# Two graph layers: the last chunk's fourth block of rows is summed inside that chunk, and second-layer products move into it

## The diff under test

The fourth block of rows of the last chunk is summed in that chunk's first two steps and no longer in the last two of the chunk before; its tails are kept two steps later, and so the last chunk's gates move from steps 0 and 1 to 2 to 4. The normalizations of pairs 0 and 1 move from the last chunk to the third, and the turns, keys and values of pairs 0 and 1 move one to two steps ahead, with the values of pair 1 and the turn of pair 2 now inside the chunk. Of the counts' arithmetic seven small operations leave VectorE and stand as six on GpSimd (`outside`). The last chunk's `add_mix` and `shifts` move into the steps of the second layer's loop, its last step is written out in another order, and in the first chunk some small products come a half to a whole step later.

```diff
+            def outside(k):
+
+                own = slice(CT * k, CT * k + CT)
+                eng.wait_ge(inside_made, 2 * k + 2)
+                eng.tensor_tensor(off_s[:, :], off_1[:, :], inside[:, :, 1], ALU.add).then_inc(off_made, 1)
+                eng.wait_ge(off_made, 4 * k + 1)
+                eng.tensor_scalar(off_0[:, :], off_s[:, :], -1.0, float(N), ALU.mult, ALU.add).then_inc(off_made, 1)
+                eng.wait_ge(off_made, 4 * k + 2)
+                eng.tensor_scalar(mn[:, :], off_0[:, :], 0.0, None, ALU.is_equal).then_inc(off_made, 1)
+                eng.wait_ge(off_made, 4 * k + 3)
+                if k == 0:
+                    eng.wait_ge(bias_kept, 3 + KT)
+                eng.tensor_scalar(mn_c[:, own], mn[:, :], -2.0 * OFF, bv_row[:, D:D + 1], ALU.mult, ALU.add) \
+                   .then_inc(off_ready, 1)
+                eng.tensor_tensor(z_one[:, :], off_1[:, :], mn[:, :], ALU.mult).then_inc(off_made, 1)
+                eng.wait_ge(off_made, 4 * k + 4)
+                eng.tensor_tensor(z_off[:, own], z_one[:, :], off_0[:, :], ALU.add).then_inc(off_ready, 1)
...
-            for i in range(0, NT - CT, 2):
-                inv_new_deviation(i, i + 2)
+            outside(0)
+            for k in range(1, NC):
+                inv_new_deviation(CT * k - CT, CT * k - 2)
+                inv_new_deviation(CT * k - 2, CT * k)
+                if k < LAST:
+                    outside(k)
             eng.wait_ge(scale_1_made, SCALES)
-            for p in range(3):
-                values_low(p)
-            inv_new_deviation(NT - 4, NT - 2)
+            values_low(0)
+            outside(LAST)
+            values_low(1)
+            values_low(2)
             outer_part(0)
-            inv_new_deviation(NT - 2, NT)
             row_sums(0)
-            for p in range(3, NQ):
+            for p in range(3, NQ - 1):
                 outer_part(p - 2)
                 row_sums(p - 2)
                 values_low(p)
-            for p in (NQ - 2, NQ - 1):
-                outer_part(p)
-                row_sums(p)
+                if p in (3, 4):
+                    inv_new_deviation(2 * p + 6, 2 * p + 8)
+            outer_part(NQ - 3)
+            row_sums(NQ - 3)
+            outer_part(NQ - 2)
+            row_sums(NQ - 2)
+            values_low(NQ - 1)
+            outer_part(NQ - 1)
+            row_sums(NQ - 1)
...
             high(1)
+            keep_row(3)
             hd_high(7)
             raw(3)
             high(2)
-            keep_row(3)
...
-                    if k == 0 and q in (4, 5):
-                        keep_z(2 * (q - 4))
-                        keep_z(2 * (q - 4) + 1)
-                    if k == 0 and q == 6:
+                    if k == 0 and q in (4, 6):
+                        keep_z(q - 4)
+                        keep_z(q - 3)
+                    if k == 0 and q == 7:
                         eng.wait_ge(scale_1_made, SCALES)
                         eng.wait_ge(sq_1_made, 3)
                         eng.activation(w_qk16[:, :, 0, :], w_qk[:, :, :], ACT.Copy, scale=w_mul_1[:, 0:1]) \
                            .then_inc(w_1_hi_made, 1)
                         eng.activation(w_v16[:, :, 0, 0:D], w_v[:, :, 0:D], ACT.Copy, scale=w_mul_1[:, 1:2]) \
                            .then_inc(w_1_hi_made, 1)
-                    if q == 1:
+                    if q == (3 if k == LAST else 1):
                         tanh_gates(k)
                     if q == 3:
                         add_half(k)
+                    if k == LAST - 1 and q >= 6:
+                        normalize(q - 6)
                     if k == LAST:
+                        if q == 1:
+                            normalize(2)
                         if q == 2:
-                            normalize(0)
+                            normalize(3)
+                        if q == 3:
+                            h1T_high(0)
                         if q == 4:
-                            normalize(1)
+                            normalize(4)
                         if q == 5:
-                            normalize(2)
-                            normalize(3)
+                            keys_high(0)
+                            h1T_high(1)
                         if q == 6:
-                            h1T_high(0)
-                            normalize(4)
-                        if q == 7:
-                            keys_high(0)
                             normalize(5)
                             values_high(0)
-                            h1T_high(1)
-
-            keys_high(1)
+                            keys_high(1)
+                        if q == 7:
+                            values_high(1)
+                            h1T_high(2)
+
             keep_a(LAST, 0, CT)
-            values_high(1)
-            h1T_high(2)
+            keys_high(2)
             tanh_mix(LAST, 0, 2)
-            keys_high(2)
-            tanh_mix(LAST, 2, CT)
             values_high(2)
             h1T_high(3)
+            tanh_mix(LAST, 2, CT)
             exponents(0, 0)
             exponents(0, 1)
-            for p in range(3, NQ):
+            for p in range(3, NQ - 1):
                 exponents(p - 2, 0)
                 keys_high(p)
                 exponents(p - 2, 1)
                 pT_high(p - 3)
-                if p + 1 < NQ:
-                    h1T_high(p + 1)
+                h1T_high(p + 1)
                 values_high(p)
-                if p in (3, 4):
-                    normalize(p + 3)
+                if p in (4, 5):
+                    normalize(p + 2)
+            exponents(NQ - 3, 0)
+            keys_high(NQ - 1)
+            exponents(NQ - 3, 1)
+            pT_high(NQ - 4)
+            exponents(NQ - 2, 0)
+            exponents(NQ - 2, 1)
+            values_high(NQ - 1)
             pT_high(NQ - 3)
-            for p in (NQ - 2, NQ - 1):
-                exponents(p, 0)
-                exponents(p, 1)
+            exponents(NQ - 1, 0)
+            exponents(NQ - 1, 1)
             pT_high(NQ - 2)
             pT_high(NQ - 1)
...
                 if k == 0:
-                    if q == 0 and place == 0:
+                    if q == 0 and place == 2:
                         query_key()
-                    if q == 0 and place == 2:
+                    if q == 1 and place == 0:
                         bias_products()
                     if q == 2 and place == 0:
                         norm_1()
                     if q == 3 and place == 2:
                         eng.wait_ge(bias_kept, 3 + KT)
                         turn_onehot(1)
-                    if q == 4:
+                    if q == 5:
                         turn_onehot(2 + place // 2)
                 if k == LAST:
+                    if q == 4 and place == 0:
+                        turn_h1(0)
                     if q == 5 and place == 2:
-                        turn_h1(0)
-                    if q == 6 and place == 2:
                         keys(0)
-                    if q == 7 and place == 0:
+                    if q == 6 and place == 0:
+                        turn_h1(1)
                         values(0, 0)
                         values(0, 1)
-                        turn_h1(1)
-                    if q == 7 and place == 2:
+                    if q == 6 and place == 2:
                         keys(1)
+                    if q == 7 and place == 0:
+                        values(1, 0)
+                        values(1, 1)
+                        turn_h1(2)
...
-                        if k < LAST:
-                            for j in range(8 * (q % 2) + 4 * half, 8 * (q % 2) + 4 * half + 4):
+
+                        js = range(8 * (q % 2) + 4 * half, 8 * (q % 2) + 4 * half + 4)
+                        if k < LAST - 1 or k == LAST - 1 and q < 6:
+                            for j in js:
                                 sums(k + 1, q // 2, j)
+                        if k == LAST and q < 2:
+                            for j in js:
+                                sums(LAST, CT - 1, j)
                     if q == 0 and k > 0:
                         attend(k, 0)
                         attend(k, 1)
-            values(1, 0)
-            values(1, 1)
-            turn_h1(2)
             keys(2)
             values(2, 0)
             values(2, 1)
             turn_h1(3)
             scores(0)
             scores(1)
-            for p in range(3, NQ):
+            for p in range(3, NQ - 1):
                 keys(p)
                 values(p, 0)
                 turn_p(p - 3)
                 values(p, 1)
-                if p + 1 < NQ:
-                    turn_h1(p + 1)
+                turn_h1(p + 1)
                 scores(p - 1)
                 gather(p - 3)
+            keys(NQ - 1)
+            turn_p(NQ - 4)
+            values(NQ - 1, 0)
+            scores(NQ - 2)
+            values(NQ - 1, 1)
+            gather(NQ - 4)
+            scores(NQ - 1)
             turn_p(NQ - 3)
```

(87 more changed lines are left out.)

## The computation

```python
# x: 2048 x 256, adj: 2048 x 2048 of 0 and 1, all float32
h = relu(layernorm(x))
# first layer, adj_a = adj_b = adj
attn_a = sigmoid(concat(adj @ h, h) @ Wa.T + ba)
attn_b = sigmoid(concat(adj @ h, h) @ Wb.T + bb)
hs = h @ W_sa
s = (hs @ a_left)[:, None] + (hs @ a_right)[None, :]
e = where(adj != 0, exp(-leaky_relu(s, 0.01)), 0)
x_a = (e / (e.sum(1) + 1e-5)) @ hs
x_b = adj @ (h @ W_gcnb) + b_gcnb
x = x + sigmoid(attn_a * x_a + attn_b * x_b)
# second layer: 32 graphs of 64 nodes, given by ptr
h = relu(layernorm(x))
q, k, v = h @ Wq.T + bq, h @ Wk.T + bk, h @ Wv.T + bv
same = graph_id[:, None] == graph_id[None, :]
a = where(same, q @ k.T / 16, 0)
scores = (a + adj + adj) * where(same, 1, -1e6)
x = x + (softmax(scores) * same) @ v
```

## The kernel as it stood

| | |
|---|---|
| median of 3 runs | 262.67 us |
| the profiled execution, its own time | 260.9 us |
| its span | 259.1 us |
| TensorE busy | 227.5 us (88%) |
| VectorE busy | 191.8 us (74%) |
| ScalarE busy | 158.5 us (61%) |
| GpSimd busy | 37.9 us (15%) |
| mean granted TensorE clock | 0.991 |

### Its profile

The page is one execution under the profiler, slowest core; times in us unless marked ns, Lnnn a source line. Parts: engine busy times, 40 slices in busy tenths (PEclk is TensorE's granted clock), DMA queues, the critical chain, the costliest instruction groups (busy, mean ns, idle before and its releaser), DMA issues.

```text
span 259.1 us, 5318 instructions
## 1 busy us (share of the span) xinstructions
PE 227.5 (88%) x2032; PEld 192.9 (74%) x2032; DVE 191.8 (74%) x481; ACT 158.5 (61%) x303; POOL 37.9 (15%) x77
## 2 busy tenths in 40 slices
PE   0688999998998999999999999999967849599962
PEld 0557887887886888888888888878855747488851
DVE  3589878699695686699963999936993366787864
ACT  3568727896666683946736937439865343577650
POOL 2442400000020000011000011000220112434440
PEclk9999999999999999999999999999997999999999
DMA  6999296029874000840400000000000000011113
GB/s 177 343 389 334 27 393 250 3 77 343 277 277 166 0 3 6 320 162 5 160 0 4 1 3 0 3 0 3 0 0 3 0 1 3 1 42 43 62 62 127
DMA packets 20091, 26.34 MB, mean 102 GB/s; under 512 B 1888, under 2 KB 11872, under 8 KB 20064
## 3 DMA queue, kind: packets, MB, share of 16 engines
q1 hardware_dynamic: 19520, 25.72, 28.9%
q10 hardware_dynamic: 544, 0.27, 0.4%
HBM read 23.88 MB, written 2.10 MB: 100 GB/s over the span
## 4 chain that ended last, share of the span: by engine, by line
PE 69%; DVE 15%; ACT 8%; issue 4%; DMA 2%; SPq 1%; DVEq 0%; ACTq 0%
PE bank_b L948 20%; PE bank_a L972 9%; PE bank_a L974 9%; PE bank_a L976 8%; PE bank_a L896 7%; PE bank_l L896 4%; PE bank_b L896 3%; DVE e_lo L1468 2%; DMA e_slot<-in_W_saT 2%; PE bank_a L1087 2%; PE bank_l L888 1%; DVE st6b L1641 1%; ACT adjt L591 1%; PE bank_a L1065 1%; DVE x_all L1636 1%
## 5 line engine op out<-in xcount | busy, mean ns | idle before, releaser
L972 PE MATMUL bank_a<-hd,e_hi 128*128 128x257 f16 x256 | 70.3, 275 | 1.5 <-DVE e_lo L1468 0.9
L974 PE MATMUL bank_a<-hd,e_hi 128*128 128x257 f16 x256 | 70.7, 276 | 0.0
L976 PE MATMUL bank_a<-hd,e_lo 128*128 128x257 f16 x256 | 69.9, 273 | 0.0
L948 PE MATMUL bank_b<-hb,adjt 128*128 128x259 f16 (+1 forms) x512 | 66.7, 273 | 0.2 <-DVE xb L1454 0.2
L948 PEld LDWEIGHTS bank_b<-hb,adjt 128*128 128x128 bf16 x512 | 49.4, 97 | 7.3 <-DVE xb L1454 0.5
L631 ACT ACTIVATE e_hi<-e_slot 128x1024 f16<-128x1024 f32 x32 | 33.7, 1052 | 33.8 <-PE bank_a L976 19.9
L1462 DVE SCALAR_TENSOR_TENSOR e_slot<-e_slot,adjt 128x1024 f32<-128x1024 f32 x32 | 39.0, 1219 | 8.6 <-ACT e_slot L624 8.6
L1468 DVE SCALAR_TENSOR_TENSOR e_lo<-e_slot,e_hi 128x1024 f16<-128x1024 f32 x32 | 39.0, 1220 | 8.5 <-ACT e_hi L631 8.5
L624 ACT ACTIVATE e_slot<-s_row,nbias 128x512 f32<-128x512 f32 x64 | 42.3, 710 | 0.3
L972 PEld LDWEIGHTS bank_a<-hd,e_hi 128*128 128x128 f16 x256 | 25.0, 98 | 6.4 <-DVE e_lo L1468 1.3
L976 PEld LDWEIGHTS bank_a<-hd,e_lo 128*128 128x128 f16 x256 | 25.4, 99 | 3.5
(11 more groups left out here) (216 smaller groups left out, 347.9 us busy)
## 6 DMA issues: line engine op xcount, KB each, us to landing
adjt<-in_adj_t SPq DMA_DIRECT2D x16, 1024.0 KB, 7.9
x_all<-in_x SPq DMA_DIRECT2D x4, 512.0 KB, 5.4
out<-adjt SPq DMA_DIRECT2D x16, 128.0 KB, 1.8
adjt<-in_x SPq DMA_DIRECT2D x3, 512.0 KB, 8.1
diag<-in_adj SPq DMA_DIRECT2D x16, 64.0 KB, 3.5
adjt<-in_x SPq DMA_DIRECT2D x2, 256.0 KB, 3.7
e_slot<-in_L_gnn_W_gcnb ACTq DMA_DIRECT2D x1, 256.0 KB, 3.9
e_slot<-in_W_saT SPq DMA_DIRECT2D x1, 256.0 KB, 5.1
```

The source lines that it names most:

```text
L948: eng.matmul(B[:, r % 2, 0:cols], adjt_block(k, j, r), hb16[:, j, part, 0:cols], start=(j == 0 and part == 0), stop=(j == NT - 1 and part ...
L972: eng.matmul(A[:, r, 0:D + 1], high, hd16[:, j, 0, 0:D + 1], start=(j == 0), stop=False, skip_group_check=True)
L974: eng.matmul(A[:, r, 0:D + 1], high, hd16[:, j, 1, 0:D + 1], start=False, stop=False, skip_group_check=True)
L976: mm = eng.matmul(A[:, r, 0:D + 1], low, hd16[:, j, 0, 0:D + 1], start=False, stop=(j == NT - 1), skip_group_check=True)
```

## On the chip

New time over old: 0.9595, so faster.

The changed kernel takes 250.88 us, the median of 4 runs (250.04 to 252.03), beside 262.62 us for the kernel before (260.11 to 264.55): a ratio of 0.9595, with a 95% interval of 0.9546 to 0.9643. Timed once more later, with six executions, it took 251.34 us beside 261.19 us, a ratio of 0.962 (0.9567 to 0.9673). Ratios leave out single executions more than 1.5% above the fastest of their kernel, medians do not, so a ratio here is not always the quotient of two medians.

The account below looks back on a forecast made before the run. TensorE, busy 88% of the span, was taken to set the end, so only its waits and low clock could be won. Gains of 3.9 + 1.0 + 1.0 + 1.6 + 1.2 + 0.5 = 9.2 us gave 253.5 us, range 250.5 to 258.0.

Parts of the forecast that it names:

- the 32 products: Long products moved from the third chunk's end into the last chunk's first steps; put at about 4 us.
- the first wait and its low clock: TensorE's wait from 192 us for VectorE's low half, then a clock of 0.58; 3.9 us expected to go.
- smaller waits: TensorE's short waits between 188 and 208 us; 1.0 us expected to go.
- the wait behind the last chunk: TensorE's 2.98 us wait between 208 and 212 us; 1.0 expected to go, with the third pair's key product still queuing.
- two normalization statistics: In what the prediction called the last step, they no longer stand ahead of the score maxima; 1.6 of 2.6 us saved.
- the reordered last step: New order of the kernel's end; might give 0.5 us.
- The windows between 220 and 228 us: Two 4 us windows where TensorE loses 1.33 and 1.27 us, placed by the prediction in the last step.
- The 1.2 us wait for the one-hot turn: First chunk: the turn waits 1.2 us for ScalarE; coming a step later was to free all of it.
- The counts: VectorE's counts lose seven small operations; no separate gain in the sum.
- The rival: Last chunk: VectorE's early low half delays attention pairs, the clock falls again; near 264.4 us, slower by over 1% given 0.03.
- the 10.0 us of losses: TensorE's waiting and low clock from 192 us on, about 10.0 us including 1.7 us for the clock.

## Looking back

### Why the prediction was right, and which terms were mis-sized

The prediction was 253.5 us, in a range of 250.5 to 258.0, with a gain of 9.2 us; the kernel took 250.88 us beside 262.62 in one comparison and 251.34 beside 261.19 in another, a gain of 11.7 and 9.9 us. The direction and the place were right, and so was the mechanism in the main: TensorE's waits and its low clock around the end of the last chunk. One step failed, three terms were mis-sized, and their errors partly cancel, so that the sum comes out better than its terms.

**The main cause.** The gain is TensorE's waiting around and behind the last chunk, and the larger part of it comes from starting the second layer's products early, not from moving the sums. Before, TensorE stood 7.0 us in three waits for VectorE's low half of the turned rows; after, 1.7 us in one. With those products and normalizations put back where they were, and the sums left in the last chunk, the kernel took 259.14 us beside 261.65 us for the kernel before (ratio 0.9859 against 0.9595 and 0.962 for the whole change). That is the time of the kernel before with nothing but the sums moved, 259.12 us, timed beside it. With the products back the three waits came to 6.1 us, and the trace from the first chunk's denominators to its end was 155.3 us long against 148.0. Of these 7.3 us about 3 are, by an estimate from the windows at a low clock and from the length of the end, a lower clock in that trace; the other 4.3 match the waits, 6.1 against 1.7 us. Products and normalizations were put back together, so their shares are not known apart.

**The sums.** The prediction named this move first. With the sums alone put back the kernel took 254.68 us against 251.34 for the changed one timed beside it, and 1.6 us more in the trace behind the first chunk; with the sums alone moved in the kernel before, it took 259.12 us beside 261.65, 1.7 us less in the trace, and about 3.4 less when one more fall of the clock in that trace is counted out. The move is worth 1.6 to 3.4 us. That is less than the 4 us at which the prediction had the 32 products. In the kernel with the sums put back the third chunk is 2.7 us longer, but the last one only 0.8 us shorter (30.6 us for 31.4): without them TensorE waits there 1.3 us, 0.7 us for a low half and 0.6 us for ScalarE.

**The waits were sized too small.** The prediction let 3.9 us of the first wait and its low clock go, 1.0 us of smaller waits and 1.0 us of the wait behind the last chunk, 5.9 us together. Measured from the traces, the first wait and its clock went whole (2.76 + 1.7 us), the smaller ones went whole too (0.6, 0.9 and 0.9 us), and the one behind the chunk went from 3.3 to 1.7 us: 8.5 us. The largest error is in the smaller waits, 2.4 us for 1.0. The step that failed is the one on the wait behind the chunk: that the third pair's key product would still queue behind the denominators and the mixing. With the values of the second pair and the turn of the third inside the chunk, it ran at 200.7 us, ahead of the last denominators at 201.0, and waited for nothing; the 1.7 us wait is the fourth pair's. From the last denominators to that product it is 7.3 us and no longer 10.5. Against this stands what the prediction did not count: in one of two traces of the changed kernel the clock fell behind that wait, which took the 1.7 us back.

**The part behind it was sized too large.** The prediction counted 1.6 us for moving two normalization statistics out of the way of the score maxima and 0.5 us for the reordered last step. With all of that put back the kernel took 252.01 us against 251.34 beside it, and 0.5 us more in the trace. The windows between 220 and 228 us, which the prediction put in the last step, lie for the most part in the first step of the second layer's loop. That step did shrink, from 8.4 to 5.3 us, but the statistics moved into the next two steps, which grew from 5.4 to 6.1 and 6.5 us, where VectorE is 3.4 to 3.8 of 4 us busy: a long wait was traded for two smaller ones. The reordered end gave nothing: from the last pair's key product to the end it is 16.5 us in the old order and 17.0 and 17.1 in the two traces of the new.

**The first chunk.** The 1.2 us wait for the one-hot turn went, as predicted. What was overlooked is that the query and key products, moved by half a step, had covered another wait: TensorE now stands 1.0 us for the kept sums at the start of the chunk. A wait of 1.0 us for the copied score rows just ahead of it went at the same time. From the end of the products before the chunk to its denominators it is 42.1 us against 43.4, 1.3 us less.

**The counts.** The seven operations that left VectorE bought nothing in the second chunk, where little else changed: it is 35.7 us long before and after, with VectorE 0.9 us less busy and TensorE never standing. In the last chunk no run has them apart.

**The rival.** The stronger story for a slower kernel was that VectorE's first low half, put ahead of the last mask, would hold back the last attention pairs. It did not: no wait of the attention products for a low half is left in the changed kernel's trace, where the kernel before had one of 0.9 us.

**Two kinds of stretch.** The Trainium skill, Perfetto Trace Analysis, Optimization Strategy, says that where the most-contended engine changes over time, interleaving those regimes may help, and that one then finds the gaps on the engine and what blocks them. This case agrees: in the kernel before VectorE was busy 15.3 us and TensorE 12.4 of the 16 us from 180 on, in the last chunk, and TensorE all of the 20 us from 228 on, in the second layer, with VectorE at 15.9. Interleaving the two took the waits for low halves from 7.0 to 1.7 us.

What stays open: the sums' place is worth 1.6 us by the traces and 3.3 by two medians taken side by side, while in the earlier comparison the kernel with the sums put back (253.22 us) was no slower than the changed kernel with twelve unread products added (253.17 us). That latter kernel took 250.48 us in the later comparison, on another chip. The executions of one kernel spread over 3 us, part of which lies before the first chunk's end: the traces of these kernels reach the first denominators anywhere between 99.3 and 103.2 us.

### What to carry to other kernels

Where the last stage of a pipeline has lost the work that filled it in the earlier ones, start the next stage's dependent chains inside it: the chain of turn, split, product and split costs its hand-overs only where nothing else is left to run, and that was worth about 4 us here at like clocks, and moving bulk work in to fill the gap 1.6 to 3.4. Size such a gain from every wait of that chain, also those a stage later. Before moving a cheap product, look what wait it covers, and before moving vector work out of one step, look how full that engine is in the next.

### What the runs showed of the hardware

The granted clock does not answer to a wait in the same way every time. Windows show it between two levels, 1.00 and 0.50 of the full clock. Behind the same wait of 1.7 us, with the same products around it, it was 0.57 over one window of 4 us in one trace of the changed kernel (the 12 products behind it took 2.74 us) and stayed at 1.00 in the other (1.49 us); in two traces with the sums put back and in one with the old order behind the last chunk it stayed up as well. Behind a wait of 3.3 us it fell in two of three traces. Behind the first key product's wait it fell where that was 2.8 and 2.0 us long, and not where it was 1.9. The Trainium skill, TensorE: Matmul & The Clock Gate, HAM oscillation — how this bites in real kernels, describes a kernel in which a long wait for a transfer brings the clock down, so that the next group of products starts at the low one. These traces agree for some of the waits and not for others, so a gain from the clock is better counted with a chance than in full: it was 1.7 us of the 10.0 us of losses that the prediction found in the kernel before.
